# Self attention: four projected pieces ahead of a tile's scores, one rotation in four on VectorE

## The diff under test

Pieces 11, 15, 19, 23, 27 and 31 are rotated by VectorE, behind the maximum of the tile's scores. All four pieces of a tile come ahead of its scores on every engine; the second tile's values are projected and copied ahead of the first scores. The scale of the mixed product (`mixed_hi`, `mixed_lo`) moves ahead of the exponential and the maximum. In the first steps of the experts two transposes move behind one half of a hidden layer.

```diff
-DVE_PIECES = (1, 3, 5, 7)
+DVE_PIECES = (1, 3, 5, 7, 11, 15, 19, 23, 27, 31)
 # GpSimd
             for t in range(TT - 2):
-                for n in range(HP + 4 * t, HP + 4 * t + 4):
+                for n in range(HP + 4 * t, HP + 4 * t + 3):
                     rotate(n)
 # ScalarE
             def tile_step(t):
-                if t < TT - 2:
-                    piece(HP + 4 * t)
-                    piece(HP + 4 * t + 1)
+                for n in range(HP + 4 * t, HP + 4 * t + 4):
+                    piece(n)
                 if t == 0:
                     norm_std(4, TT)
+                    for i in range(VC):
+                        tile_values(1, 1, i)
                 if t == TT - 3:
                     norm_std(0, TT // 2)
                 own_scores(t)
-                if t < TT - 2:
-                    piece(HP + 4 * t + 2)
-                    piece(HP + 4 * t + 3)
-                exps(t)
                 if t > 0:
                     mixed_hi(t - 1)
+                exps(t)
                 if t in (1, 3):
                     tile_hi((t + 3) // 2)
-                for i in range(VC):
-                    tile_values(t + 1, (t + 1) % 2, i)
+                if t > 0:
+                    for i in range(VC):
+                        tile_values(t + 1, (t + 1) % 2, i)
                 diagonal(t)
 # VectorE
-            def tile_step(t, meanwhile=None):
-                rope(HP + 4 * t)
-                rope(HP + 4 * t + 1)
+            def tile_step(t):
+                for n in range(HP + 4 * t, HP + 4 * t + 4):
+                    rope(n)
                 if t == 0:
                     norm_stats(4, TT, s["x1_ready"], lambda t: t + 1)
...
                 if t + 4 < TT:
                     tile_norm(t + 4)
-                below_max(t)
-                if t < TT - 2:
-                    rope(HP + 4 * t + 2)
-                    rope(HP + 4 * t + 3)
                 if t > 0:
                     mixed_lo(t - 1)
-                probabilities(t, (lambda: tile_lo((t + 3) // 2)) if t in (1, 3) else meanwhile)
-                if t > 0 and not meanwhile:
+                below_max(t)
+                rotate(HP + 4 * t + 3)
+                probabilities(t, (lambda: tile_lo((t + 3) // 2)) if t in (1, 3) else None)
+                if t > 0:
                     add_out(t - 1)
 # TensorE, project_values
                 elif t == 0:
                     pe.wait_ge(s["x1_ready"], TT)
+                elif t == 1:
+                    pe.wait_ge(s["va_ready"], VC)
                 else:
                     pe.wait_ge(s["sc_ready"], t)
 # TensorE, head_scores
-                pe.wait_ge(s["va_ready"], (t + 1) * VC)
+                if t > 0:
+                    pe.wait_ge(s["sc_ready"], t)
+                pe.wait_ge(s["va_ready"], max(t + 1, 2) * VC)
 # TensorE
             def tile_step(t):
-                if t < TT - 2:
-                    project(HP + 4 * t)
-                    project(HP + 4 * t + 1)
+                for n in range(HP + 4 * t, HP + 4 * t + 4):
+                    project(n)
+                if t == 0:
+                    project_values(1)
                 head_scores(t)
-                if t < TT - 2:
-                    project(HP + 4 * t + 2)
-                    project(HP + 4 * t + 3)
                 if t > 0:
                     head_mix(t - 1)
-                if t in (1, 3):
-                    tile_t((t + 3) // 2)
-                project_values(t + 1)
-                if t > 0:
+                    if t in (1, 3):
+                        tile_t((t + 3) // 2)
+                    project_values(t + 1)
                     head_out(t - 1)
 # TensorE, first steps of the experts
             out_half(1, 1, 0).then_inc(s["y_half"], 1)
-            stream_t(4)
-            stream_t(5)
             pe.wait_ge(s["silu_done"], 2)
             pe.wait_ge(s["w1_ready"], 4)
             hidden_half(1, 3, 0)
+            stream_t(4)
+            stream_t(5)
```

More of the change, by code:

```diff
@@ L1061, in tile_step @@
                     norm_stats(0, TT // 2, s["x2_ready"], lambda t: t + 1)
-                    nc.vector.scalar_tensor_tensor(nmr[:], mv[:, 0:TT // 2, 0], -1.0, rstd[:, 0:TT // 2], ALU.mult, ALU.mult)                      .then_inc(s["nmr_ready"], 1)
+                    nc.vector.scalar_tensor_tensor(nmr[:], mv[:, 0:TT // 2, 0], -1.0, rstd[:, 0:TT // 2], ALU.mult, ALU.mult)\
+                      .then_inc(s["nmr_ready"], 1)
                 if t + 4 < TT:
                     tile_norm(t + 4)
-                below_max(t)
-                if t < TT - 2:
-                    rope(HP + 4 * t + 2)
-                    rope(HP + 4 * t + 3)
                 if t > 0:
                     mixed_lo(t - 1)
-                probabilities(t, (lambda: tile_lo((t + 3) // 2)) if t in (1, 3) else meanwhile)
-                if t > 0 and not meanwhile:
+                below_max(t)
+                rotate(HP + 4 * t + 3)
+                probabilities(t, (lambda: tile_lo((t + 3) // 2)) if t in (1, 3) else None)
+                if t > 0:
                     add_out(t - 1)
```

## The computation

```python
def _L0_attn_ref(x, qkv_w, qkv_b, out_w, out_b):     # x is layer-normalised, 32 x 32 x 256
    B, S, _ = x.shape
    H, D = (NUM_HEADS, HEAD_DIM)                     # 16, 64
    qkv = (x @ qkv_w + qkv_b).reshape(B, S, 3, H, D)
    q, k, v = jnp.transpose(qkv, (2, 0, 3, 1, 4))
    q, k = _rope(q, k, S, D)
    attn = jax.nn.softmax(jnp.einsum('bhqd,bhkd->bhqk', q, k) / math.sqrt(D), axis=-1)
    out = jnp.einsum('bhqk,bhkd->bhqd', attn, v)
    return jnp.transpose(out, (0, 2, 1, 3)).reshape(B, S, H * D) @ out_w + out_b
...
x = x + _L0_attn_ref(_layernorm(x), ...)
x = x + _L0_ffn_ref(_layernorm(x), ...)
```

## Baseline

| | |
|---|---|
| time, median of 3 runs | 626.87 us (626.68 to 629.14) |
| the profiled execution | 628.84 us, span 627.1 us |
| TensorE matmul busy | 590.5 us (94%) |
| VectorE busy | 467.3 us (75%) |
| ScalarE busy | 372.1 us (59%) |
| GpSimd busy | 404.9 us (65%) |
| self attention, 236 to 366 us | 40 slices of 15.7 us: TensorE at 9 to 10 tenths but for slices 17 and 23, at 5 and 6 |

### One profiled run, no edit

One profiled execution on the slowest core, in us unless ns is written; L12 is line 12 of the kernel. 1 busy time (PEld: TensorE's weight loads), 2 busy tenths in 40 slices (PEclk: granted clock), 3 DMA queues, 4 the chain that ended last, 5 costly groups with the idle time before them and its releaser, 6 DMA issues.

```text
span 627.1 us, 12913 instructions
## 1 busy us (share of the span) xinstructions
PE 590.5 (94%) x4144; PEld 503.2 (80%) x4144; DVE 467.3 (75%) x815; ACT 372.1 (59%) x866; POOL 404.9 (65%) x404
## 2 busy tenths in 40 slices
PE   5999999999999989598999699899999999999997
PEld 5788888888888879598989588688888888888884
DVE  5599999999999887974557455475777777777773
ACT  4677777777777625385665676654444444444441
POOL 4577675767676744758567870086777777777940
PEclk9999999999999999698999899899999999999999
DMA  7111212121212005243323120017955556555401
GB/s 239 43 52 51 75 50 75 50 75 50 75 50 75 1 1 132 53 102 102 69 68 68 35 67 2 0 51 164 205 141 132 133 146 151 146 135 133 121 1 67
DMA packets 40526, 53.15 MB, mean 85 GB/s; under 512 B 7601, under 2 KB 29617, under 8 KB 40497
## 3 DMA queue, kind: packets, MB, share of 16 engines
q1 hardware_dynamic: 40496, 52.78, 32.5%
HBM read 43.06 MB, written 1.31 MB: 71 GB/s over the span
## 4 chain that ended last, share of the span: by engine, by line
PE 74%; POOL 12%; issue 7%; ACT 3%; DVE 2%; DMA 1%; SPq 0%; DVEq 0%; POOLq 0%
PE ps L1258 19%; PE ps L1260 18%; PE ps L1259 18%; POOL qkT L498 6%; PE ps L1323 5%; PE ps L1311 5%; POOL sw L494 5%; PE ps L1338 5%; PE ps L1468 1%; POOL resid L505 1%; PE ps L1479 1%; ACT probs L607 1%; POOL qkT L494 1%; DMA resid<-in_x 1%; PE ps L1530 0%
## 5 line engine op out<-in xcount | busy, mean ns | idle before, releaser
L509 POOL TENSOR_TENSOR w_hi<-w_raw,ones 128x256 fp32r<-128x256 f32 x80 | 76.0, 949 | 73.8 <-PE ps L1260 73.8
L1136 DVE TENSOR_TENSOR wqkv_lo<-tq,wqkv_hi 128x512 fp32r<-128x512 f32 x80 | 71.8, 935 | 62.1 <-ACT wqkv_hi L797 62.1
L797 ACT ACTIVATE wqkv_hi<-tq 128x512 fp32r<-128x512 f32 x80 | 46.6, 625 | 76.4 <-PE ps L1260 73.8
L511 POOL TENSOR_TENSOR w_lo<-w_raw,w_hi 128x256 fp32r<-128x256 f32 x80 | 84.3, 1054 | 6.3
L430 POOL TENSOR_TENSOR probs<-probs,rsum 128x512 f32<-128x512 f32 x32 | 49.4, 1545 | 53.2 <-DVE rsum L918 53.2
L1200 DVE TENSOR_TENSOR tq<-tq,cwb 128x512 f32<-128x512 f32 x64 | 71.9, 1161 | 0.8 <-ACT tq L788 0.6
L788 ACT ACTIVATE tq<-ps,hbias 128x512 f32<-128x512 f32 x72 | 49.6, 689 | 33.5 <-PE ps L1260 32.8
L902 DVE SCALAR_TENSOR_TENSOR cT_lo<-c_raw,nclT,cT_hi 128x256 fp32r<-128x256 f32 x64 | 65.6, 1063 | 1.2 <-ACT cT_hi L587 1.1
L1258 PE MATMUL ps<-xT_hi,w_hi 128*128 128x512 f32 x160 | 64.1, 401 | 1.9 <-ACT tq L788 1.0
L1260 PE MATMUL ps<-xT_hi,w_lo 128*128 128x512 f32 x160 | 64.0, 400 | 0.0
L1259 PE MATMUL ps<-xT_lo,w_hi 128*128 128x512 f32 x160 | 63.6, 398 | 0.0
(11 more groups left out here) (211 smaller groups left out, 1723.3 us busy)
## 6 DMA issues: line engine op xcount, KB each, us to landing
cwb<-cw_scratch SPq DMA_DIRECT2D x64, 256.0 KB, 3.9
c_raw<-in_keys_t SPq DMA_DIRECT2D x32, 256.0 KB, 2.6
w_raw<-in_L_ffn_w SPq DMA_DIRECT2D x64, 128.0 KB, 3.3
sw<-tq SPq DMA_DIRECT2D x56, 128.0 KB, 2.3
wraw<-in_L_attn_qkv_w SPq DMA_DIRECT2D x24, 128.0 KB, 2.4
w_raw<-in_L_ffn_sw SPq DMA_DIRECT2D x16, 128.0 KB, 2.5
resid<-in_x SPq DMA_DIRECT2D x2, 512.0 KB, 5.1
wraw<-in_L_attn_out_w SPq DMA_DIRECT2D x8, 128.0 KB, 2.6
```

The lines of the kernel that those rows point to most:

```text
L509: nc.gpsimd.tensor_tensor(hi, raw, one, ALU.mult).then_inc(s["ffn_hi_ready"], 1)
L511: return nc.gpsimd.tensor_tensor(lo, raw, f32(hi), ALU.subtract)
L1136: nc.vector.tensor_tensor(h_lo[par][:, cols], hid[par][:, cols], f32(h_hi[par][:, cols]), ALU.subtract)\
```

## Timing with the edit

Run time went up by 2.7%.

The kernel after took 644.68 us (median of 4 runs, 642.68 to 645.49) against 627.47 us for the kernel before: ratio 1.0266, 95% interval 1.0233 to 1.0299. It is slower by 17 us. The profiled execution took 644.77 us, its span is 643.0 us.

A forecast was written before the change was run, and what follows sets the result against it. It took TensorE, close to busy in self attention, and a VectorE-ScalarE softmax loop of nearly its length as the bound. Loop +3, first scores +5, later waits -4, transposes -1 us: +3 to +4 us on 627, 630.5 us, range 621 to 637.

The forecast's parts named there:

- its four terms: Self attention and after: loop about +3 us, first scores +5 us, later rotation waits 4 us back, moved transposes about 1 us back.
- The loop: Self attention: ScalarE copies scores, VectorE makes softmax, ScalarE writes diagonal and evicts pieces, then next scores; about +3 us.
- GpSimd's rotations are not the bound, so taking six away shortens no chain by 16 us: Self attention: GpSimd waits 43.1 us for swapped data, so removing six pieces of about 2.7 us shortens no chain by 16 us.
- VectorE and ScalarE run a loop beside TensorE's work: Self attention, between TensorE's waits: one interval took 16.9 us, only 2.1 us waiting for TensorE; the change lengthens it.
- The loop grows from 16.9 to 17.8 us a tile, +3 us in all: Softmax loop: evictions +1.6 us, rotation for ropes +0.9 us, mixed product 0.5 us; 17.8 instead of 16.9 us, about +3 us.
- the credit for the two ropes that leave: VectorE, between maximum and probabilities: two ropes, 1.9 us, give way to one rotation of 2.8 us, +0.9 us.
- One tile like another: Softmax loop: one interval, 309.20 to 326.06, 16.9 us, stood for the three or four tiles of the steady part.
- The mixed product ahead of the maximum adds 0.5 us a tile: VectorE's softmax: the mixed product in front of the maximum adds perhaps 0.5 us to the loop.
- Ahead of the first scores nothing is gained, the first softmax comes 6 us later, and that costs 5 us: Before first scores: pieces and values fill TensorE's 6.7 us, but ropes, statistics and evictions delay softmax some 6 us; +5 us.
- 4 us come back from later waits for rotations: Self attention: TensorE's three later waits ahead of scores total 7.8 us, of which 4 us come back.
- 1 us from the moved transposes: Transposes moved behind a hidden half in the experts: about 1 us gained.
- The strongest way to the other side: Self attention: VectorE's instructions shorten, the loop fits under TensorE's work, most of 14.5 us returns: 617 us; faster 0.27.

## Looking back

### Why the prediction had the direction and missed the size

The prediction was 630.5 us with a range up to 637 us; 644.68 us were measured. It forecast a kernel slower by 3 to 4 us, and gave slower a chance of one half; it became slower by 17.2 us. Along the profiled executions its four terms measured: up to the copy of the second tile's scores +6.7 us where +5 us was forecast, from there to the sixth tile's +13.5 us where the loop's +3 us was forecast, from there to the eighth tile's -3.9 us where -4 us was forecast, and behind that -0.4 us where -1 us was forecast. The loop is the term that missed.

**The main cause.** VectorE's six rotations stand inside the softmax of a tile, between the maximum and the sum, and ScalarE's diagonal, the next tile's pieces, their score copy and so TensorE wait behind that softmax. In two of the tiles VectorE also makes the lower half of the transposed rows (`xT_lo`) behind the rotation, and TensorE's next projections wait for it directly. With the six rotations put back on GpSimd the kernel took 632.14 us, 12.5 us less. With them left on VectorE but moved behind the tile's probabilities it took 633.93 us, 10.8 us less, which the noise doesn't tell from 632.14 us. So the place costs, and rotations on VectorE as such cost little. In the later place they were also shorter, 1.3 to 2.1 us instead of 1.4 to 3.5 us, as GpSimd had mostly ended its own; how much of the price is the place and how much is this slowing, no run separates.

**The second cause.** The values of the second tile ahead of the first scores. With them alone put back behind the scores the kernel took 641.09 us, 3.6 us less. The same step with the rotations on GpSimd and the mixed product in its old place took the kernel from 632.43 to 628.52 us, 3.9 us less. By the medians the two prices add up: 644.68 - 12.5 - 3.6 = 628.6 us. The kernel before with only the order of the four pieces and the moved transposes took 628.52 us, 1.0007 times the kernel before (0.9991 to 1.0024). By the ratios (1.0266 - 0.0173 - 0.0051 = 1.0042) some 0.35% more is left over, which the intervals of about 0.3% to either side cover.

Point by point:

- *GpSimd's rotations are not the bound, so taking six away shortens no chain by 16 us.* Right. GpSimd's wait for swapped data grew from 43.1 to 68.0 us.
- *VectorE and ScalarE run a loop beside TensorE's work (score copy, softmax, diagonal, the next pieces), and the change lengthens it.* Right: from the second to the sixth score copy 69.3 us became 82.8 us, and with the rotations on GpSimd 72.3 us.
- *The loop grows from 16.9 to 17.8 us a tile, +3 us in all.* This is the step that failed. The mean became 82.8 / 4 = 20.7 us, +13.5 us in all; with the rotations on GpSimd 10.5 us of that were gone. The forecast added 3.0 us to a tile, but let only 0.9 us of it lengthen the loop, because it took the 2.1 us in which ScalarE waits for TensorE's scores ahead of a copy as room. And it put the rotation at 2.8 us, which took 1.78 + 1.65 = 3.4 us while GpSimd rotated too: from the start of the subtraction of the maximum to the sum of the second tile the kernel after took 4.7 us, with the rotations on GpSimd 1.5 us. Nothing speaks against the credit for the two ropes that leave: with only the order of the pieces changed, which adds the evictions and takes the ropes away, three steps of four took 17.0 us.
- *One tile like another.* The forecast took one interval, 16.9 us, for all, and here its size was lost. From the second to the sixth copy the four steps grew by 4.2, 1.1, 4.1 and 4.1 us. In the third tile the room was there, and +1.1 us is close to the forecast. In the second and fourth VectorE makes `xT_lo` behind the rotation, and all four pieces of the next tile now need it ahead of their scores. So the rotation held TensorE itself: it waited 3.35 and 2.76 us for `xT_lo`, with the rotations on GpSimd 1.1 us at most, its scores came later, and there was no room left. Of the 10.5 us that the rotations cost, 8.0 us came in these two tiles and the rest in the third and fifth. The step from the fifth to the sixth copy grew mainly for another reason, as with the rotations on GpSimd it still grew by 2.9 us: VectorE makes layer-norm statistics there, now behind four ropes, and ScalarE waits for them ahead of its copy, 4.13 us in the kernel after, 4.15 us with the rotations on GpSimd, 2.93 us in the kernel before. The forecast counted such statistics ahead of the first scores only.
- *The mixed product ahead of the maximum adds 0.5 us a tile.* Wrong for the time as a whole. It held the maximum up by 1.9 to 3.0 us, but with the rotations on GpSimd either order took the same (632.14 and 632.43 us), and with the rotations on VectorE the old order took 647.36 us, no less than 644.68 us, as TensorE's output projection then waited 13.5 us for the mixed product.
- *Ahead of the first scores nothing is gained, the first softmax comes 6 us later, and that costs 5 us.* Right as a mechanism: TensorE waited 7.2 us there instead of 6.7 us, the first copy came 5.5 us later, and the first mix waited 5.0 us. The price was the 3.6 us above.
- *4 us come back from later waits for rotations.* Right: from the sixth to the eighth copy 25.5 us became 21.6 us, as the scores of the seventh tile no longer wait for the last rotations. It is the order of the pieces that gives this, as with the rotations on GpSimd the same stretch took 21.0 us.
- *1 us from the moved transposes.* Not seen. From the last score copy to the end the kernel before took 257.8 us and the kernel after 257.3 us. The two transposes were not tried alone.
- *The strongest way to the other side: VectorE's instructions fall to their shorter times as GpSimd has less to do.* This did not happen where it mattered. GpSimd rotates its three pieces just when VectorE rotates the fourth.

What stays open: the rotation's price was measured within the rest of the change; the rotation alone in the order of the kernel before was not tried. Nor was a kernel in which VectorE's rotation keeps its place while GpSimd stands still, which would tell the place from the slowing, nor one that moves `xT_lo` alone; its part is read from the waits and the steps of the traces.

### What to carry to other kernels

Before work moves to an engine with idle time, ask where in that engine's order it lands: a 3.4 us rotation ahead of a result that other engines wait for cost 12.5 us over six tiles, and the same rotation further on, behind that result, at most some 2 us, which is within the noise. Taking work off a busy engine brought nothing here, as a second loop of nearly the same length ran beside it; measure that loop from one repetition to the next, in every kind of tile it has, and add the whole of what is put into it. A wait for another engine is room only where the added work doesn't hold that engine too: here the rotation on VectorE held TensorE in two of the tiles.

### What the hardware showed that I had not expected

One rotation on VectorE took 0.68 + 0.69 = 1.4 us at 272 us, when GpSimd had nothing to do, and 1.78 + 1.65 = 3.4 us at 288.6 us, while GpSimd rotated. GpSimd's own instructions lengthened there too (timeline of GpSimd, kernel after):

```profile
284.20 1.27 POOL L494 TENSOR_TENSOR sw<-sw,rope_sin 128x512 f32<-128x512 f32 x1 [16.64 <-DMA sw<-tq]
285.54 1.30 POOL L498 TENSOR_TENSOR qkT<-qkT,sw 128x512 f32<-128x512 f32 x1
...
289.76 1.73 POOL L494 TENSOR_TENSOR sw<-sw,rope_sin 128x512 f32<-128x512 f32 x1
291.57 1.59 POOL L498 TENSOR_TENSOR qkT<-qkT,sw 128x512 f32<-128x512 f32 x1
```

The Trainium skill, "SBUF — State Buffer", section "Who interferes with whom", states that a VectorE instruction with two inputs in SBUF contends with a GpSimd instruction that reads SBUF, and that `tensor_reduce` does not. The trace agrees: the rotation has two such inputs and more than doubled, while the reductions beside it kept 0.67 to 0.69 us. So the last of four rotations on VectorE is slow as long as GpSimd still works on the other three, and it slows GpSimd's as well.

TensorE also ran slower for a while behind a wait (timeline of TensorE, kernel after; the same matmul 128x256, line by line):

```profile
295.06 0.33 PE L1258 MATMUL ps<-xT_hi,wqkv_lo 128*128 128x256 f32 x1
295.18 0.42 PE L1256 MATMUL ps<-xT_hi,wqkv_hi 128*128 128x256 f32 x1
295.40 0.42 PE L1257 MATMUL ps<-xT_lo,wqkv_hi 128*128 128x256 f32 x1
...
298.59 0.28 PE L1257 MATMUL ps<-xT_lo,wqkv_hi 128*128 128x256 f32 x1
298.71 0.28 PE L1258 MATMUL ps<-xT_hi,wqkv_lo 128*128 128x256 f32 x1
```

These follow the 3.35 us wait that ended at 294.36 us. At first the starts are 0.12 us apart; from 295.18 to 298.39 us it is 0.21 us, then 0.12 us again. The granted clock was 0.50 from 295.2 to 298.4 us and 1.00 from 298.6 us on: the lower and the upper level, 1.2 and 2.4 GHz. Between 280 and 298 us the granted clock was 0.78, where the kernel before and the one with the rotations on GpSimd had 0.91.
